# Four-layer graph network on one core: another order of work at the border to layer 2, exponentials of a chunk in one place, degrees three pairs sooner

### What is the reference?

```python
def L0(x, adj):                      # four heads
    q, k, v = split(x @ Wqkv + bqkv)
    s = q @ k.T * SCALE + graph_bias * adj
    return softmax(where(adj == 0, -1e9, s)) @ v @ Wout + bout
def L1(x, adj, W, a):
    Wh = x @ W
    e = leaky_relu((Wh @ a[:256])[:, None] + (Wh @ a[256:])[None, :], 0.2)
    e = where((adj > 0) | eye(N), e, -9e15)
    return softmax(e, axis=1) @ Wh
def L2(x, adj, W, b):
    d = adj.sum(axis=1) ** -0.5      # 0 where infinite
    return (d[:, None] * adj * d[None, :]) @ x @ W.T + b
def L3(H, A, W):
    d = A.sum(axis=1) ** -0.5
    return relu((d[:, None] * A * d[None, :]) @ H @ W)
for layer in (L0, L1, L2, L3):
    x = layernorm(x + layer(x))
```

### Which lines change?

Only four row sums (items 0 to 3) are made by VectorE; items 4 to 19 go to ScalarE, and of their masks the odd ones to GpSimd. The transposed x has eight places instead of four, in the second half of `weights`, so that the first seven blocks are transposed and multiplied for the destination terms in one row and the Wh blocks follow; two loads of the second adjacency chunk wait for half or all of these blocks. The source terms are copied by ScalarE, per half of a block. The four exponentials of the next chunk are made in pair 14, and the degrees from pair 12 of chunk 6.

```diff
LEAD = ITEMS + CT
-    XT_RING = 4
-    DVE_ROWS = 12
+    DVE_ROWS = 4
     RING = 6
...
-        v_xT = view(weights, HALF_BIG + 3 * CT * QC, XT_RING, DH * CN)
+        v_xT = view(weights, HALF_BIG + 2 * CT * QC, CHUNKS, DH * CN)
         w_rows = view(dst_row, 3 * D, DH, D)
...
                                              op1=ALU.mult).then_inc(edges, 1)
-        EARLY_ROWS = {0: (12, 13), 1: (14, 15), 2: (16,), 3: (17,), 4: (18,), 5: (19,)}
-        ROWS_IN_BEAT = {24: (0, 1), 25: (2, 3), 26: (4, 5), 27: (6, 7), 28: (8, 9), 29: (10, 11)}
-        EARLY_MASKS = {2: (12, 14), 3: (15,), 6: (16, 18)}
-        EARLY_MAXIMA = {0: (0, 1, 2, 3), 1: (4, 5, 6, 7), 2: (8, 9), 3: (10, 11)}
+        ROWS_IN_BEAT = {24: (0, 1), 25: (2, 3)}
+        ROWS_BY_X = {u: (4 + u,) for u in range(CHUNKS - 1)}
+        ROWS_BY_WH = {0: (11, 12), 1: (13,), 2: (14, 15), 3: (16,), 4: (17,), 7: (18, 19)}
+        MASKS_BY_X = {2: (4,), 3: (6,), 5: (8,)}
+        MAXIMA_BY_X = {1: (0,), 2: (1, 2), 3: (3,), 4: (4, 5), 5: (6,), 6: (7, 8, 9)}
+        LAST_MASKS = (12, 14, 15)
         LAST_MAXIMA = (12, 13, 14, 15)
-        EARLY_LOGITS = {4: (1, 2, 3), 5: (4, 5), 6: (6, 7), 7: (8, 9)}
+        WH_BEFORE_LAST = 2
         TILES_IN_1 = {pair: range(3 * pair, 3 * pair + 3) for pair in range(8)}
...
                 load_first_adj(sync, 1)
-            if at == 23:
-                load_first_adj(sync, 2)
             if at == 25:
...
                 load_x(sync, 16, 30, 1)
+                load_first_adj(sync, 2)
                 load_first_adj(sync, 3)
...
             sync.dma_start(w_in, w2_rows).then_inc(w_in_loaded, 16)
-            sync.wait_ge(shared.turned, shared.beats)
+            load_x(sync, 30, 32, 2)
+            sync.wait_ge(wh_made, NT // 2)
             load_adj(1, 2)
-            load_x(sync, 30, 32, 2)
             sync.wait_ge(wh_made, NT)
...
                     masks(ITEMS * c + LEAD + pair)
-                if c == CHUNKS - 2:
-                    degrees()
+                    if c == CHUNKS - 2 and pair == 12:
+                        degrees()
             for C in range(CHUNKS - 1, 3 * CHUNKS):
...
                 for half in range(DH):
-                    last = pe.matmul(upper[2 + u % 2], wa_wide[:, half, :], v_xT[:, u % XT_RING, half * CN:(half + 1) * CN],
+                    last = pe.matmul(upper[2 + u % 2], wa_wide[:, half, :], v_xT[:, u, half * CN:(half + 1) * CN],
                                      start=half == 0, stop=half == DH - 1)
...
             def make_wh(u):
-                wait(pe, wh_read, u)
                 if u == 0:
...
                 for t in range(CT):
+                    if t % 2 == 0:
+                        wait(pe, wh_read, 2 * u - 1 + t // 2)
                     for half in range(DH):
                         at = half * CN + t * P
-                        last = pe.matmul(quad[:, t, 0:D + 1], v_xT[:, u % XT_RING, at:at + P],
+                        last = pe.matmul(quad[:, t, 0:D + 1], v_xT[:, u, at:at + P],
                                          w_ext[:, half, :], start=half == 0, stop=half == DH - 1)
...
                 last.then_inc(w_turned, 1)
-            turn_x(pe, 1)
-            make_dst(0)
-            turn_x(pe, 2)
-            make_dst(1)
-            make_dst(2)
+            for u in range(CHUNKS - 1):
+                if u + 1 < CHUNKS - 1:
+                    turn_x(pe, u + 1)
+                make_dst(u)
             for u in range(CHUNKS):
-                if u + 3 < CHUNKS:
-                    turn_x(pe, u + 3)
+                if u == WH_BEFORE_LAST:
+                    turn_x(pe, CHUNKS - 1)
+                    make_dst(CHUNKS - 1)
                 if u == CHUNKS - 2:
...
                 make_wh(u)
-                if u + 3 < CHUNKS:
-                    make_dst(u + 3)
             def turn_pair(c, pair):
...
                 if g < 2:
-                    pe.wait_ge(wh_read, CHUNKS)
+                    pe.wait_ge(wh_read, 2 * CHUNKS)
                 wait(pe, pT_ready, g - 1)
...
                 act.wait_ge(v_turned, u + 1)
-                wait(act, wh_made, CT * (u - XT_RING + 1))
-                act.activation(v_xT[:, u % XT_RING, :], four[:, 0:DH, :].rearrange("p a b -> p (a b)"), ACT.Copy)\
+                act.activation(v_xT[:, u, :], four[:, 0:DH, :].rearrange("p a b -> p (a b)"), ACT.Copy)\
                    .then_inc(v_ready, 1)
...
                 act.activation(x_tile(m, 2), quad[:, 2 * part:2 * part + 2, 0:D], ACT.Copy).then_inc(wh_kept, 1)
-            for u in range(3):
+            def keep_src(u, part):
+                m = CT * u + 2 * part
+                act.activation(minus_src[:, m:m + 2], quad[:, 2 * part:2 * part + 2, D:D + 1].rearrange("p a b -> p (a b)"),
+                               ACT.Copy, scale=-1.0).then_inc(wh_read, 1)
+
+            for u in range(CHUNKS - 1):
                 keep_xT(u)
+                for e in ROWS_BY_X[u]:
+                    add_rows(e)
             for u in range(CHUNKS):
-                if u + 3 < CHUNKS:
-                    keep_xT(u + 3)
+                if u == WH_BEFORE_LAST:
+                    keep_xT(CHUNKS - 1)
                 for part in range(2):
-                    if u >= CHUNKS - 2:
-                        exponential(2 * (u - CHUNKS + 2) + part)
                     keep_wh(u, part)
-                for e in EARLY_ROWS.get(u, ()):
+                    keep_src(u, part)
+                if u in (CHUNKS - 3, CHUNKS - 2):
+                    for t in range(2):
+                        exponential(2 * (u - CHUNKS + 3) + t)
+                for e in ROWS_BY_WH.get(u, ()):
                     add_rows(e)
...
                         exponential(ITEMS * c + CT + pair)
-                    elif pair >= PAIRS - 2 and c + 1 < CHUNKS:
-                        for t in range(2):
-                            exponential(ITEMS * (c + 1) + 2 * (pair - PAIRS + 2) + t)
+                    elif pair == PAIRS - 2 and c + 1 < CHUNKS:
+                        for t in range(CT):
+                            exponential(ITEMS * (c + 1) + t)
                     if c == CHUNKS - 1:
...
                 dve.wait_ge(max_steps, 3 * c + 1)
-                if c == 0:
-                    dve.wait_ge(wh_read, 1)
+                dve.wait_ge(wh_read, 2 * (c + 1))
                 dve.scalar_tensor_tensor(out=max_sum[:], in0=max_dst[:], scalar=4.0, in1=minus_src[:, at],
...
                 dve.tensor_copy(dst_row[:, u * CN:(u + 1) * CN], upper[2 + u % 2]).then_inc(dst_ready, 1)
-            def keep_src(u):
-                dve.wait_ge(wh_kept, 2 * (u + 1))
-                dve.tensor_scalar(minus_src[:, CT * u:CT * (u + 1)], quad[:, :, D:D + 1].rearrange("p a b -> p (a b)"),
-                                  -1.0, None, ALU.mult).then_inc(wh_read, 1)
-
-            for u in range(3):
+            for u in range(CHUNKS - 1):
                 keep_dst(u)
-            dve.wait_ge(row_added_dve, DVE_ROWS)
-            dve.tensor_copy(row_part[:, 0:CT, 0:DVE_ROWS // CT].rearrange("p t n -> p n t"), first_rows)\
-                .then_inc(row_added_dve, 1)
-            for u in range(CHUNKS):
-                keep_src(u)
-                if u == 4:
-                    logits(0)
-                if u + 3 < CHUNKS:
-                    keep_dst(u + 3)
-                if u == CHUNKS - 2:
-                    keep_w()
-                for e in EARLY_MASKS.get(u, ()):
+                if u == 0:
+                    dve.wait_ge(row_added_dve, DVE_ROWS)
+                    dve.tensor_copy(row_part[:, 0:CT, 0:DVE_ROWS // CT].rearrange("p t n -> p n t"), first_rows)\
+                        .then_inc(row_added_dve, 1)
+                for e in MASKS_BY_X.get(u, ()):
                     masks(e)
-                for e in EARLY_MAXIMA.get(u, ()):
+                for e in MAXIMA_BY_X.get(u, ()):
                     read_max(e)
-                if u in (3, 4):
-                    for e in LAST_MAXIMA:
-                        read_half_max(e, u - 3)
-                if u == 4:
-                    make_shift(0)
-                for e in EARLY_LOGITS.get(u, ()):
-                    logits(e)
+            masks(10)
+            for e in (10, 11):
+                read_max(e)
+            for e in LAST_MASKS:
+                masks(e)
+            for half in range(2):
+                if half == 1:
+                    keep_dst(CHUNKS - 1)
+                for e in LAST_MAXIMA:
+                    read_half_max(e, half)
+            make_shift(0)
+            for e in range(6):
+                logits(e)
+            keep_w()
+            for e in (16, 18):
+                masks(e)
+            for e in range(6, 10):
+                logits(e)
             for e in range(10, 13):
...
                         invert_sums(c)
+                        if c == CHUNKS - 2:
+                            sum_rows()
                     if c == CHUNKS - 1:
...
```

(2 more changed lines are left out.)

### What did one profiled run look like?

How to read it: one execution, slowest core, us unless ns; L and a number is a source line. 1 busy time by engine, 2 the same in 40 slices (tenths; PEclk the granted TensorE clock), 3 DMA queues, 4 the chain that set the end, 5 groups by cost and what they waited for, 6 DMA issues and landing times.

```text
span 3007.9 us, 45374 instructions
## 1 busy us (share of the span) xinstructions
PE 2946.6 (98%) x16612; PEld 2182.2 (73%) x16612; DVE 2101.2 (70%) x3607; ACT 1885.6 (63%) x2705; POOL 750.4 (25%) x454
## 2 busy tenths in 40 slices
PE   8999999999999999999998999999999999999998
PEld 5777777777777777777775555555558888788886
DVE  6777777777777777777757977888535645655454
ACT  4677777777777777777774777777653333433332
POOL 2123331233312333123302455445500101000000
PEclk9999999999999999999999999999999999999999
DMA  6555566555664556645535354444279898999882
GB/s 187 153 156 179 180 197 179 150 179 178 202 179 149 179 178 200 176 151 179 172 111 212 129 176 155 154 154 157 70 183 224 202 206 203 219 210 217 197 202 57
DMA packets 387181, 521.84 MB, mean 173 GB/s; under 512 B 38672, under 2 KB 316432, under 8 KB 370576
## 3 DMA queue, kind: packets, MB, share of 16 engines
q1 hardware_dynamic: 361920, 432.41, 52.1%
q10 hardware_dynamic: 18144, 66.07, 7.0%
q0 software_dynamic: 6896, 20.45, 2.3%
HBM read 430.71 MB, written 88.08 MB: 172 GB/s over the span
## 4 chain that ended last, share of the span: by engine, by line
PE 87%; DVE 4%; DMA 3%; issue 3%; ACT 2%; POOL 1%; SPq 1%; POOLq 0%; DVEq 0%; ACTq 0%
PE at_o L615 14%; PE gl_four L1508 12%; PE at_turn L589 10%; PE at_turn L602 9%; PE gl_quad L1561 7%; PE gl_quad L1562 7%; PE gl_quad L1563 7%; PE at_score L589 5%; PE at_score L602 5%; PE gl_quad L1491 3%; PE at_mixed L624 2%; PE gl_four L1534 2%; DMA adjT<-at_probs 1%; DMA gl_first_weights<-in_adj 1%; DVE at_probs L875 1%
## 5 line engine op out<-in xcount | busy, mean ns | idle before, releaser
L726 ACT ACTIVATE at_probs<-at_probs,at_minus_max 128x1024 f32<-128x1024 f32 x512 | 581.6, 1139 | 10.2 <-DVE at_minus_max L880 9.4
L875 DVE CUSTOM_DVE_ANT_0 at_probs<-at_turn,at_bias 128x1024 f32<-128x1024 f32 x336 | 407.9, 1214 | 185.9 <-PE at_turn L589 183.1
L512 POOL TENSOR_SCALAR at_masked<-at_bias 128x512 bf16<-128x512 f32 x180 | 365.0, 2048 | 498.3 <-DMA at_bias<-in_adj 405.5
L735 ACT ACTIVATE at_pT<-at_turn 128x1024 f32<-128x1024 f32 x342 | 345.8, 1023 | 220.6 <-PE at_turn L602 220.6
L615 PE MATMUL at_o<-at_pT,at_values 128*64 128x256 f32 x4096 | 470.3, 382 | 0.0
L1508 PE MATMUL gl_four<-gl_early,gl_first_wh 128*128 128x512 f32 x1024 | 462.4, 594 | 4.3 <-ACT gl_early L1635 4.3
L1660 ACT ACTIVATE gl_split<-gl_units 128x1024 fp32r<-128x1024 f32 x256 | 263.8, 1056 | 278.6 <-PE gl_quad L1563 278.6
L615 PEld LDWEIGHTS at_o<-at_pT,at_values 128*64 128x64 f32 x4096 | 282.4, 137 | 172.9 <-issue 43.2
L1561 PE MATMUL gl_quad<-gl_split,gl_rows_hi 128*128 128x512 f32 x1024 | 402.3, 393 | 4.7 <-DVE gl_split L1858 4.7
L1562 PE MATMUL gl_quad<-gl_split,gl_rows_hi 128*128 128x512 f32 x1024 | 398.5, 389 | 0.0
L1563 PE MATMUL gl_quad<-gl_split,gl_rows_lo 128*128 128x512 f32 x1024 | 398.5, 389 | 0.0
(11 more groups left out here) (136 smaller groups left out, 3861.9 us busy)
## 6 DMA issues: line engine op xcount, KB each, us to landing
gl_units<-adjT SPq DMA_DIRECT2D x512, 256.0 KB, 7.8
at_bias<-in_adj SPq DMA_DIRECT2D x128, 512.0 KB, 6.0
gl_first_weights<-in_adj SPq DMA_DIRECT2D x32, 2048.0 KB, 9.5
at_values<-v_heads ACTq DMA_DIRECT2D x126, 512.0 KB, 4.1
at_probs<-in_adj SPq DMA_DIRECT2D x208, 256.0 KB, 3.4
adjT<-at_probs SPq DMA_DIRECT2D x832, 64.0 KB, 2.7
gl_early<-x SPq DMA_DIRECT2D x160, 128.0 KB, 2.7
adjT<-gl_early SPq DMA_DIRECT2D x192, 64.0 KB, 1.8
```

Source lines behind the costliest of these rows:

```text
L512: pool.tensor_scalar(masked[:, g % MASKS, :], part, 0.0, MASKED / SCALE, ALU.is_equal, ALU.mult)\
L726: act.activation(part, part, ACT.Exp, bias=minus_max[:, k, t:t + 1], scale=1.0, accum_out=sums[:, k, t, pp:pp + 1]).then_inc(prob_ready, 1)
L735: act.activation(pT[:, j % PT_SLOTS, :], place[:], ACT.Copy).then_inc(pT_ready, 1)
L875: dve.tensor_tensor_reduce(out=ring[:, place_in_ring(u, pp), t, :], in0=place[:], in1=bias[:, t, at], scale=SCALE, scalar=LOWEST, op0=ALU. ...
```

### What were the times without the change?

| | before |
|---|---|
| median of 3 runs | 3010.39 us (3010.27 to 3011.62) |
| profiled execution | 3009.67 us |
| its span | 3007.9 us |
| TensorE busy | 2946.6 us (98%) |
| VectorE busy | 2101.2 us (70%) |
| ScalarE busy | 1885.6 us (63%) |
| GpSimd busy | 750.4 us (25%) |
| mean granted TensorE clock | 0.995 |

### What was expected?

The prediction took TensorE, 98% busy after the change, as the bound: 3010.4 us less 27 (18 border, 5.5 exponentials, 3.5 degrees) is 2983.5 us, range 2976 to 2993 us.

### What happened to the run time?

The edit saved 1.0% of the run time.

| | before | after |
|---|---|---|
| median of 4 runs | 3010.33 us (3009.11 to 3011.62) | 2979.24 us (2978.39 to 2981.14) |
| profiled execution | 3009.67 us | 2979.79 us |
| its span | 3007.9 us | 2978.0 us |
| TensorE busy | 2946.6 us | 2938.3 us |
| VectorE busy | 2101.2 us | 2090.7 us |

The changed kernel takes 0.9897 of the time of the one before, 95% interval 0.9884 to 0.9911: 31.1 us less by the medians, 29.9 us by the two spans.

The account below looks back on a forecast made before the run.

Parts of the forecast that it names:

- The border term: Border of layers 1 and 2: layer 2's first transposes come near 1645 instead of 1664.1 us; minus 18 us.
- The exponentials: Six chunk borders: four exponentials in pair 14 end before the next chunk's first transposes need them; minus 5.5 us.
- The degrees: Last chunk: degrees sooner free the scaling that holds ScalarE, for which TensorE stops twice, 4.1 us in all; minus 3.5 us.
- The strongest way to slower: Border blocks: ScalarE becomes the limit, TensorE at low clock, blocks take twice as long; about 3018 us; slower 0.02.

### Why was the prediction right?

The kernel was forecast at 2983.5 us and took 2979.2 us.

**The main cause.** At the border to layer 2 the row sums and the source terms on VectorE held TensorE up, and both left it. The stretch from the first transpose of x to the first transposes of layer 2 fell from 73.3 to 54.7 us, 18.7 of the 27.6 us that the change gave in all.

*The row sums.* TensorE's second product for the destination terms waits for the last adds of layer 1 (L914). In the kernel before they stood behind twelve row sums and masks in VectorE's order and started 10 us after the matmul whose result they add (it ended at 1593.70 us); in the changed kernel they follow on it directly. VectorE before and after:

```profile
1603.88 0.87 DVE L914 SCALAR_TENSOR_TENSOR at_acc<-at_mixed,at_inv_sum,at_acc 128x256 f32<-128x256 f32 x2
...
1590.75 0.88 DVE L914 SCALAR_TENSOR_TENSOR at_acc<-at_mixed,at_inv_sum,at_acc 128x256 f32<-128x256 f32 x2 [7.34 <-PE at_mixed L624]
```

With row sums 4 to 11 and their masks put back on VectorE in the changed kernel the stretch is 66.1 us, 11.5 us more, the kernel takes 2991.4 us (0.9929 of the time before), and the idle time of 7.74 us is back exactly.

*The source terms.* In the kernel before the seventh block's wait, the longest with 5.42 us, was for source terms that stood behind three logits; the Wh that they belong to had been copied by 1646.24 us:

```profile
1646.88 4.45 DVE L1802 SCALAR_TENSOR_TENSOR gl_first_weights<-gl_first_dst_row,gl_minus_src,gl_first_weights 128x1024 f32<-128x1024 f32 x3
...
1651.26 0.15 DVE L1926 TENSOR_SCALAR gl_minus_src<-gl_quad 128x4 f32<-128x4 f32 x1
```

With the source terms alone moved to ScalarE in the old kernel, and handed back per half of a block, the stretch is 63.9 us, 9.4 us less, and the kernel takes 0.9972 of its time.

Between that kernel (63.9 us) and the changed one with the row sums back (66.1 us) stand the blocks in one row, the loads and the places of row sums 12 to 19 and of the first exponentials: 2.2 us longer, not shorter. So the new order of the blocks is no gain by itself with the row sums on VectorE. What it is worth with them on ScalarE was not tried alone, nor were the row sums moved alone in the old order; the 11.5 us are what they cost in the new order.

**The border term.** The prediction took 18 us off, from a count of TensorE's own work (seven products and five transposes in 16.4 us, eight blocks and the last transposes in 31 us) and 4 us of waits and copies. The border got 18.7 us shorter to the first transposes and 17.9 us to the first product. The parts came out too: 16.6 us, 31.8 us without the waits inside, and, from the first of these products on, 4.1 us of waits for ScalarE and a load (1.8, 1.0, 0.8, 0.3 and 0.2). The count was the right method, because TensorE really became the limit: its clock stayed at the full level.

**The exponentials.** The prediction said that four in pair 14 would end before the next chunk's first transposes need them, and took 5.5 us off for the waits that they cost at six chunk borders. They gave 1.19 us at each, 7.1 us: the wait of 0.97 us, and 0.22 us more around each stop, where products and transposes do not overlap as they else do. In the changed kernel a chunk takes 71.20 us with the exponentials in two pairs and 70.01 us with all four in one. ScalarE's timeline shows why. Before, the last two worked until 1731.3 us, and the transposes started at 1731.47 us:

```profile
1730.19 1.13 ACT L1627 ACTIVATE gl_first_weights<-gl_first_weights,gl_shift 128x1024 f32<-128x1024 f32 x1
```

With all four in one pair they end at 1709.3 us, ahead of the transposes that need them at 1710.37 us. The copy behind them starts without idle time and ends at 1710.3 us, still ahead of its product at 1711.24 us:

```profile
1704.79 1.14 ACT L1626 ACTIVATE gl_first_weights<-gl_first_weights,gl_shift 128x1024 f32<-128x1024 f32 x1
...
1708.19 1.13 ACT L1626 ACTIVATE gl_first_weights<-gl_first_weights,gl_shift 128x1024 f32<-128x1024 f32 x1
...
1709.32 1.00 ACT L1634 ACTIVATE gl_early<-gl_quad 128x1024 f32<-128x1024 f32 x1
```

**The degrees.** The prediction laid both waits of TensorE in the last chunk, 4.1 us in all, to the scaling factors that come from the degrees, and took 3.5 us off. Only the first was theirs. Before, ScalarE stood 6.6 us for the factors:

```profile
2167.52 1.31 ACT L1647 ACTIVATE gl_rows_hi<-gl_early,gl_row_scale 128x256 fp32r<-128x256 f32 x3 [6.59 <-POOL gl_row_scale L1393]
```

This is gone, and it gave 4.4 us in its step: 2.4 us of wait and 1.7 us of low clock behind it (eight products in 5.28 instead of 3.60 us, at a granted clock of 0.69), which the prediction had not counted. The second wait is still there, with 1.9 us where it was 1.7: ScalarE stands 6.1 us (5.8 us before) for a load of rows of x2, the result of layer 2, from memory. In the profile of the changed kernel the eight products behind it took 5.40 us, at a granted clock of 0.69, where before they took 3.70 us at 1.00:

```profile
2160.13 5.40 PE L1507 MATMUL gl_four<-gl_early,gl_first_wh 128*128 128x512 f32 x8 [1.95 <-ACT gl_early L1634]
```

That is the 2.0 us that this profile lost in the last part. Four variants of the changed kernel with the degrees as early waited 1.63 to 2.16 us there and ran the products in 3.70 us, so the loss is not shown to be a price of the early degrees. With the degrees put back late the kernel takes 2984.7 us (0.9907 of the time before, which is not clear of the changed kernel's 0.9897), and its step is 6.0 us longer, 4.2 us net of the last part. So this term came near by luck: one wait too many was set against a low clock left out.

**The sum.** Forecast were 27 us; the stretch from the first transpose of x to layer 3 is 27.6 us shorter. That is closer than all the terms deserve. The border was right, with 17.9 us to the first product for its 18. The exponentials gave 1.6 us more than their 5.5 and the degrees' step 0.9 us more than its 3.5, and the last part took 2.0 us back that no term had. The medians differ by 31.1 us, 3.5 us more than this stretch. Of the 29.9 us between the two spans 2.3 us lie outside it, nearly all of them in a part of layer 1 that the change leaves alone.

The strongest way to slower was ScalarE as the limit of every block, with TensorE at the low clock and blocks that take twice as long. It did not come: ScalarE's copies cost 0.2 us of waits in the eight blocks. Its price of 3018 us does not follow from its own terms either; 31 us more than 2983.5 us are 3014.5 us. One row sum did cost something. ScalarE took row sum 13 ahead of the copy of the last transposed x, and TensorE stood 1.8 us; ScalarE's timeline:

```profile
1616.59 1.06 ACT L1616 ACTIVATE gl_first_weights<-gl_first_weights 128x1024 f32<-128x1024 f32 x1
...
1617.63 1.02 ACT L1663 ACTIVATE gl_first_weights<-gl_four 128x1024 f32<-128x1024 f32 x1
```

The copy, free to start at about 1616.9 us with the transposes' end, began at 1617.63 us, so the row sum accounts for 0.7 of the 1.8 us and the copy itself for the rest. The Trainium skill says in "PSUM — Partial Sum Buffer", section "Engine vs sequencer instructions", that the queue of ScalarE is a strict FIFO. The trace is in line with it but does not test it, since the row sum was already running when the copy came free.

### What carries over to other kernels?

A small operation that hands a buffer back to TensorE belongs on the engine that has just read that buffer, and directly behind that read; in the queue of another engine its price is that engine's backlog (here 9.4 us for eight operations of 0.15 us in the old order, and 5.2 us in the new one even at better places). Where a change makes TensorE the limit again, count TensorE's own rows at full clock from the first point that is fixed, and add waits; summing up the removed waits alone leaves out the low clock behind them (here 1.7 us behind a wait of 2.4 us). Before adding exponentials or sums to a pair, look at whether the work has to end by the next pair or only by the one behind it: four in one early pair beat two and two, by 1.2 us a chunk.

### What was unexpected of the hardware?

- After short idle times TensorE's next eight products came at the full clock in some profiles and not in others. Waits of 1.59 to 1.72 us were followed by 3.70 us in all four cases; 1.95 us by 5.40 us, but 1.99 and 2.16 us by 3.70 us; 2.43 us by 5.28 us, but 2.44 us by 3.70 us; 2.65 us by 6.78 us and 3.23 us by 5.40 us. The granted clock of these products was 1.00 where they took 3.70 us, 0.68 or 0.69 where they took 5.28 or 5.40 us, and 0.54 in the 6.78 us. The price of a wait near 2 us varies by 1.7 us or more.
- Masks of 128 x 1024 took 3.6 to 5.1 us on GpSimd and mostly 0.69 us on VectorE. The Trainium skill says in "SBUF — State Buffer", section "SBUF: two separate sides", that a GpSimd operation that reads SBUF and a VectorE operation with two SBUF inputs exclude each other for the whole instruction. The timeline of the changed kernel, 1603 to 1610 us, differs:

```profile
1604.66 4.55 POOL L1185 TENSOR_SCALAR gl_first_weights<-gl_first_weights 128x1024 f32<-128x1024 f32 x1 [1.52 <-ACT gl_first_weights L1616]
...
1606.26 1.44 DVE L1761 CUSTOM_DVE_ANT_0 gl_first_weights<-gl_first_dst_row,gl_first_weights 128x1024 f32<-128x1024 f32 x1
...
1607.63 1.21 DVE L1761 CUSTOM_DVE_ANT_0 gl_first_weights<-gl_first_dst_row,gl_first_weights 128x1024 f32<-128x1024 f32 x1
```

  Two maxima, with two SBUF inputs each, ran inside one GpSimd mask; one was 0.2 us longer than the usual 1.21 us, the other was not. GpSimd's spans are rough, though.
- The first transpose of x came between 1588.75 and 1593.26 us over eight profiles, behind a layer 1 whose matmuls are the same in all. A difference between two executions can hold part of these 4.5 us without any cause in the change, so stretches between fixed points are compared here.
